# Two attentions: the loads of x and context issued from ScalarE's queue instead of SyncE's

## The diff under test

The two loads leave SyncE's queue. ScalarE issues them in the last group of a batch, in block 0, behind that block's exponentials and ahead of the copies of the group before (`take_out`). The waits ahead of them are the same, and so are sizes and tiles. The first loads (batches 0 and 1) stay with SyncE.

```diff
@@ SyncE, in the loop over groups
                         load_residual(o + 1)
-                    if g == 3 and b + 2 < B:
-                        load_x(b + 2)
-                        load_ctx(b + 2)
                     if y + 1 < NY:
                         maximum_rows(y + 1)
@@ ScalarE
+            def load_ahead(b):
+
+                act.wait_ge(s_t, b * ST)
+                act.dma_start(x_tile[:], x_in[b].rearrange("(t p) d -> p t d", p=P)).then_inc(s_x_in, 16)
+                act.wait_ge(s_ctx_lo, b * DT)
+                act.dma_start(ctx_raw[:], ctx_t[b]).then_inc(s_ctx_in, 16)
@@ ScalarE, in the loop over groups and blocks
                         exponential(y, k, 2)
                         exponential(y, k, 3)
+                        if (g, k) == (3, 0) and b + 2 < B:
+                            load_ahead(b + 2)
                         if k == 0 and y:
                             take_out(y - 1)
```

## The computation

```python
def attn(query, ctx, W, b):                      # both layers
    q, k, v = heads(query @ Wq.T + bq), heads(ctx @ Wk.T + bk), heads(ctx @ Wv.T + bv)
    # layer 1 only: q, k = rope(q), rope(k); a key is seen if it is at most 256 behind the query
    return merge(softmax(q @ k.T / sqrt(32)) @ v) @ Wo.T + bo

x = x + tanh(g_xattn[0]) * attn(layernorm(x), ctx, ...)
x = x + tanh(g_ffn[0]) * quantised_mlp(layernorm(x), ...)
x = x + tanh(g_xattn[1]) * attn(layernorm(x), ctx, ...)
x = x + tanh(g_ffn[1]) * mixture_of_experts(layernorm(x), ...)
```

## Where the time went without the edit

| what | value |
|---|---|
| time, median of 3 runs | 4116.81 us (4114.51 to 4117.94) |
| profiled execution: its time | 4119.7 us |
| profiled execution: its span in the profile | 4117.9 us |
| TensorE busy (matmul) | 3640.8 us, 88% of the span |
| VectorE busy | 2403.7 us, 58% |
| ScalarE busy | 1570.6 us, 38% |
| GpSimd busy | 1514.8 us, 37% |
| mean granted TensorE clock | 0.937 |
| first attention, 60 to 780 us: TensorE busy, granted clock | 674.70 of 720 us, 0.96 |
| second attention, 2050 to 2960 us: TensorE busy, granted clock | 815.94 of 910 us, 0.93 |
| load of `x`, 1 MB: issue to landing, median | 5.9 us |
| load of context, 1 MB: issue to landing, median | 8.0 us |
| row of maxima in the first attention: issue to landing, median and longest (25 of them) | 1.8 us, 1.8 us |
| row of maxima in the second attention: issue to landing, median and longest (25 of them) | 1.8 us, 10.1 us |
| the row of maxima issued at 2801.90 us: to landing | 7.0 us |
| first attention, one last group: load of `x` issued, row of maxima issued | 743.18 us, 752.01 us |

### One profiled run, no edit

One profiled execution on the slowest core, in us unless ns is written; L12 is line 12 of the kernel. 1 busy time (PEld: TensorE's weight loads), 2 busy tenths in 40 slices (PEclk: granted clock), 3 DMA queues, 4 the chain that ended last, 5 costly groups with the idle time before them and its releaser, 6 DMA issues. The chain is left out here.

```text
span 4117.9 us, 51878 instructions
## 1 busy us (share of the span) xinstructions
PE 3640.8 (88%) x18748; PEld 2543.4 (62%) x18748; DVE 2403.7 (58%) x4263; ACT 1570.6 (38%) x2591; POOL 1514.8 (37%) x1317
## 2 busy tenths in 40 slices
PE   6999999995699998069869999999977999999998
PEld 3444444442588877058745555555536899889997
DVE  4666666664555687866556677666636333333332
ACT  2444444442233675931123343334431233233331
POOL 2556565654211691000033344333314232333331
PEclk8999999996899999589979999999987999999999
DMA  3333333322355673565433333233344234433322
GB/s 121 86 109 96 90 94 102 110 82 82 113 176 175 208 243 138 189 227 164 146 101 81 111 98 105 80 104 103 90 162 148 54 87 95 95 80 89 90 54 26
DMA packets 226223, 474.43 MB, mean 115 GB/s; under 512 B 43184, under 2 KB 61488, under 8 KB 220720
## 3 DMA queue, kind: packets, MB, share of 16 engines
q1 hardware_dynamic: 194224, 378.83, 30.3%
q0 software_dynamic: 17920, 41.95, 5.7%
q10 hardware_dynamic: 13824, 50.34, 3.0%
HBM read 246.04 MB, written 132.12 MB: 92 GB/s over the span
## 5 line engine op out<-in xcount | busy, mean ns | idle before, releaser
L417 ACT ACTIVATE a_probs<-a_pst 128x512 f32<-128x512 f32 (+3 forms) x1024 | 462.6, 503 | 994.3 <-PE a_pst L936 523.4
L673 DVE TENSOR_REDUCE a_negmax<-a_pa 128x2 f32<-128x1024 f32 x256 | 313.8, 1226 | 257.9 <-PE a_pa L919 257.4
L936 PE MATMUL a_pst<-a_q_stack,a_k_stack 97*128 97x512 f32 (+3 forms) x1024 | 377.6, 431 | 34.5 <-issue 22.0
L670 DVE CUSTOM_DVE_ANT_0 a_pa<-a_pa,a_mask_row 128x384 f32<-128x384 f32 (+2 forms) x512 | 225.4, 482 | 266.9 <-PE a_pa L919 266.4
L548 POOL TENSOR_TENSOR a_acc<-a_acc,a_probs 128x512 f32<-128x512 f32 x256 | 321.4, 1288 | 147.4 <-ACT a_probs L417 147.4
L936 PEld LDWEIGHTS a_pst<-a_q_stack,a_k_stack 97*128 97x128 f32 x1024 | 184.7, 195 | 266.4 <-ACT a_probs L417 163.5
L2491 PE MATMUL e_ph<-e_xt_hi,e_w_hi 128*128 128x320 f32 x1024 | 317.6, 310 | 1.5 <-issue 1.5
L2491 PE MATMUL e_ph<-e_xt_lo,e_w_hi 128*128 128x320 f32 x1024 | 317.4, 310 | 0.0
L2491 PE MATMUL e_ph<-e_xt_hi,e_w_lo 128*128 128x320 f32 x1024 | 317.3, 310 | 0.0
L2144 POOL DMA_INDIRECT out<-e_out,e_target_i x80 | 127.1, 1588 | 480.1 <-DVE e_out L2389 315.7
L2410 DVE TENSOR_TENSOR e_g_lo<-e_g,e_g_hi 128x640 fp32r<-128x640 f32 x128 | 106.1, 829 | 332.4 <-ACT e_g_hi L2238 332.4
(11 more groups left out here) (276 smaller groups left out, 9024.0 us busy)
## 6 DMA issues: line engine op xcount, KB each, us to landing
b_raw<-up_raw SPq DMA_DIRECT2D x96, 512.0 KB, 4.4
a_q_stack<-a_qk_hi SPq DMA_DIRECT2D x512, 64.0 KB, 2.0
a_k_stack<-a_qk_hi SPq DMA_DIRECT2D x512, 64.0 KB, 2.0
e_raw<-in_w SPq DMA_DIRECT2D x16, 2048.0 KB, 9.4
gate_raw<-f_out ACTq DMA_DIRECT2D x48, 512.0 KB, 2.6
f_work<-gate_raw SPq DMA_DIRECT2D x96, 256.0 KB, 4.5
up_raw<-f_out ACTq DMA_DIRECT2D x48, 512.0 KB, 4.3
a_ctx_raw<-in_ctx_t SPq DMA_DIRECT2D x16, 1024.0 KB, 8.0
```

The costliest lines, as they stand in the source:

```text
L417: act.activation(probs[:, k % 2, j, 0:(q1 - q0) * P], pst[:, n % NS, q0 * P:q1 * P], ACT.Exp, scale=SCALE).then_inc(s_exp, 1)
L670: dve.tensor_tensor_reduce(tile, tile, mask_row[:, PW - (k1 - k0) * P:PW], 1.0, -3.0e38, ALU.add, ALU.max, negmax[:, j + u, q:q + 1]).then ...
L673: dve.tensor_reduce(negmax[:, j:j + 2, q:q + 1], pa[:], AX.X, ALU.max).then_inc(s_max, 1)
L936: mm = pe.matmul(out[:, q0 * P:q1 * P], k_stack[0:NR, y % 2, j, k * P:(k + 1) * P], q_stack[0:NR, y % 2, j, q0 * P:q1 * P], start=True, st ...
```

## Measured

The kernel now needs 0.86% less time.

| | before | after |
|---|---|---|
| time, median | 4115.66 us (4108.75 to 4117.94, 4 runs) | 4079.62 us (4076.12 to 4083.45, 4 runs) |
| ratio, 95% interval | | 0.9914 [0.9895, 0.9932] |
| span of the profiled execution | 4117.9 us | 4074.3 us |
| mean granted TensorE clock | 0.937 | 0.944 |

The kernel became faster by 36.0 us by the medians.

The account below looks back on a forecast made before the run. The prediction took TensorE, nearly always busy in both attentions, to set the pace. From 4116.8 us it took 18.3 us of waits and 12 us of low clock, giving 4086.5 us, with a range of 4074 to 4107 us.

Parts of the forecast that it names:

- a wait for the row: Second attention, batch ends: TensorE idles until the row of maxima lands, 7 us after issue instead of 1.8 us.
- The wait of 18.3 us: Second attention, last six batches: TensorE's five waits for the row of maxima, all 18.3 us to be saved.
- The clock term: TensorE behind four long waits: about 3.8 us of low clock each, 15 us together, of which 12 us were counted.
- long waits only: Second attention: TensorE's clock is 0.62 over 10 us behind a long wait, but stays 1.00 behind one of 1.7 us.
- Nothing to gain in the first attention: First attention: the row goes out about 8 us behind the loads and lands in 1.8 us, so no gain.
- The two issues on ScalarE: ScalarE: issuing both loads takes about 1.1 us, hidden ahead of a copy behind which it sat idle for 2.75 us.
- The strongest case for a slower kernel: Inside groups: unhidden issues and competing loads cost about 1.1 us in 12 places, long waits stay; 4130 us, slower chance 0.03.
- The sum, 4086.5 us: Whole kernel: 4116.8 us less 18.3 us of waits and 12 us of low clock.

## Afterwards

### Why the prediction was right, and where a size was off

The main cause of the measured outcome: in the second attention a small transfer that TensorE waits for, the row of maxima, was issued about 2 us behind 2 MB of loads that nobody needed soon, and at five batch ends it landed after 5.9 to 10.1 us instead of 1.8 us. TensorE waited 18.3 us for it, and its clock fell behind four of the five waits. With nothing changed but that in the second attention the two loads went out directly behind the row, from the same SyncE queue, the kernel took 4082.32 us, beside 4079.62 us with the change; its row landed after 1.8 us at four of the five ends and after 3.2 us at the other, and no first score waited.

- That TensorE's idle time, which the profile puts down to "issue", is a wait for the row: right. The profile names no DMA there. Adding up shows it: at one batch end the row was issued at 2801.90 us and landed 7.0 us later, and the first score began 0.1 us behind that. In the trace after, the wait is gone at all five ends.
- The wait of 18.3 us taken in full: right. No first score waits there after the change, and over the same work TensorE's other waits are the same (22.5 us before, 22.4 us after).
- The clock term, 12 us for a low clock behind four long waits that would be given back, was mis-sized: it measured 15.2 us. I had taken off 3 us for dips that might come without a wait; at all five ends the clock is 1.00 after the change. The clock read 0.62, 0.54, 0.66 and 0.66 over 10 us behind four of the waits before. Waits and clock give 33.5 us; from just ahead of the first of the five ends to the end of the attention the lead of the kernel after grows by 34.2 us. The section "HAM oscillation — how this bites in real kernels" in the page TensorE: Matmul & The Clock Gate of the Trainium skill describes the pattern: TensorE waits for a DMA, its clock is throttled, and the work behind the wait starts cold. This trace agrees at two of the five ends: behind the waits of 5.91 and 3.99 us the clock was already at 0.50 when TensorE started again. Behind those of 3.85 and 2.86 us it was still 1.00 at the start and was at 0.50 within 2 us, with TensorE busy again, and behind 1.70 us it did not fall.
- The prediction let the clock fall behind long waits only, and stay up behind 1.7 us. That was too simple. With the loads issued from ScalarE at the old moment, a wait of 1.32 us was followed by a clock of 0.66 over 10 us, while 1.70 us in the kernel before and 1.08 us in that run were followed by 1.00. The sum did not rest on it, since the change removes the waits altogether; a change that only shortens them would have been priced too high. That run saved 10.5 us of waiting and only 11.0 us of time in all.
- Nothing to gain in the first attention, where the row of maxima already landed after 1.8 us: right as far as the runs can tell, to some 4 us. With the change there alone the kernel took 4112.59 us against 4114.7 us, ratio 1.0 [0.9991, 1.001].
- The two issues on ScalarE hide in front of a copy: right. TensorE's waits for ScalarE did not grow: the only one listed behind the change, 0.4 us for a copy, is in the kernel before as well, in a batch that has no loads.
- The strongest case for a slower kernel, the loads competing with the stack writes (the writes that arrange queries and keys for the next group), did not come about. With the loads put ahead of all stack writes in SyncE's queue the kernel took 4080.71 us.
- The sum, 4086.5 us, lies 6.9 us above the measured 4079.62: 3.2 us are the clock term, 1.1 us the start (4116.8 us, where the median came to 4115.66), and the other 2.6 us are within the spread of the runs (4108.75 to 4117.94 before).

What the words of the change suggest, that ScalarE's queue is what helps, is a small part of it. With the loads issued from ScalarE at the old moment, the kernel took 4103.67 us: 11 us of 36. From SyncE, behind the row or ahead of the stack writes, it gained 32.4 and 34.0 us.

### What to carry to other kernels

Before a large load is issued, look at what small transfer comes next, from any queue, and who waits for it: put the small one first, or the large one early enough to be over. Another queue alone took away only a part here, about a third of the row's delay. Where the profile shows "issue" in front of an instruction that needs a DMA's data, compare the DMA's landing with its usual one (here 7.0 and 1.8 us), and count with the wait the low clock that follows it.

### What was not expected of the hardware

- A queue of its own was worth something to a small transfer. With 2 MB in flight and issued some 2 us ahead, the row took 28.8 us over five ends from another queue than the loads, and 39.2 us from the same one (9 us would be undisturbed). That DMAs of both queues share the engines would alone have let me expect no difference.
- The delay followed the bytes ahead: 30.2 us beyond the usual with 2 MB in the same queue, 11.7 us with 1 MB, though the other 1 MB was issued 0.57 us behind the row, and 1.4 us with both loads behind it, though at the first of the ends the DMA engines were then busy for 94% of the next 10 us.
- The clock fell behind a wait of 1.32 us (0.66 over 10 us, from about 2 us behind the wait's end on), and not behind one of 1.70 us elsewhere (1.00). What else decides it was not tested.
- At the start of the second attention two loads of 1 MB still stand ahead of a row of maxima; it lands after 8.3 us in the kernel after, and TensorE's wait of 9.4 us ends with it. Turning that order round was not tried; by a landing after 1.8 us, an estimate is 6.5 us at most.
